# Key parts stored and loaded in another order: pair innermost in memory, part innermost in the key stack

**Profile.** How to read it: one execution, slowest core, us unless ns; L and a number is a source line. 1 busy time by engine, 2 the same in 40 slices (tenths; PEclk the granted TensorE clock), 3 DMA queues, 4 the chain that set the end, 5 groups by cost and what they waited for, 6 DMA issues and landing times. The chain is left out here.

```text
span 3561.2 us, 72479 instructions
## 1 busy us (share of the span) xinstructions
PE 2432.3 (68%) x25784; PEld 1614.6 (45%) x25784; DVE 1897.0 (53%) x2676; ACT 1380.8 (39%) x2793; POOL 564.2 (16%) x324
## 2 busy tenths in 40 slices
PE   5666666664021888888863994377488888886796
PEld 3444444442010566666641552155356666664453
DVE  3332332332987677766746446722266776775444
ACT  2222222221000566666641442122256666664242
POOL 0000000000634000000000992144200000000000
PEclk8788777877555799999975997566589999998798
DMA  6777777775001888888833772100298887883212
GB/s 171 203 206 210 201 206 206 206 205 158 0 23 34 164 159 158 163 160 157 162 84 70 176 175 61 30 15 15 69 166 161 160 164 161 162 165 84 72 64 61
DMA packets 249724, 468.84 MB, mean 132 GB/s; under 512 B 127679, under 2 KB 181999, under 8 KB 237343
## 3 DMA queue, kind: packets, MB, share of 16 engines
q1 hardware_dynamic: 249639, 467.76, 57.6%
HBM read 320.02 MB, written 147.64 MB: 131 GB/s over the span
## 5 line engine op out<-in xcount | busy, mean ns | idle before, releaser
L730 DVE TENSOR_REDUCE xa_mx<-banks 112x2 f32<-112x1000 f32 x768 | 876.5, 1195 | 414.2 <-PE banks L628 413.5
L695 ACT ACTIVATE xa_probs<-banks 125x448 f32<-125x448 f32 x1536 | 728.5, 547 | 354.5 <-PE banks L641 347.3
L628 PE MATMUL banks<-xa_kstack,xa_qstack 98*112 98x500 bf16 x1536 | 491.3, 403 | 148.0 <-DMA xa_qstack<-query_parts 126.8
L641 PE MATMUL banks<-xa_qstack,xa_kstack 98*128 98x112 bf16 (+1 forms) x6144 | 485.4, 216 | 71.2 <-ACT xa_qstack L700 69.2
L641 PEld LDWEIGHTS banks<-xa_qstack,xa_kstack 98*128 98x128 bf16 (+1 forms) x6144 | 383.2, 100 | 218.2 <-ACT xa_qstack L700 110.8
L570 DVE TENSOR_SCALAR kv_kparts<-banks,kv_bk 128x500 bf16<-128x500 f32 x192 | 141.2, 735 | 430.1 <-DMA values<-kv_values 374.0
L661 PE MATMUL banks<-xa_probs,xa_v 125*32 125x112 f32 x12288 | 355.9, 264 | 9.4 <-issue 8.5
L553 ACT ACTIVATE kv_kparts<-banks,kv_bk 128x500 bf16<-128x500 f32 x192 | 130.0, 677 | 590.9 <-PE banks L494 590.9
L494 PE MATMUL banks<-kv_kparts,negb_sb 128*128 128x500 bf16 x384 | 148.6, 477 | 284.7 <-DVE kv_kparts L570 283.9
L1155 DVE TENSOR_TENSOR ex_weighted<-ex_relu,ex_cB 128x448 f32<-128x448 f32 x264 | 175.7, 666 | 250.9 <-ACT ex_relu L1147 227.7
L661 PEld LDWEIGHTS banks<-xa_probs,xa_v 125*32 125x32 f32 x12288 | 293.4, 111 | 31.4 <-issue 12.1
(11 more groups left out here) (213 smaller groups left out, 2358.3 us busy)
## 6 DMA issues: line engine op xcount, KB each, us to landing
key_parts<-kv_kparts SPq DMA_DIRECT2D x512, 140.6 KB, 3.1
xa_kstack<-key_parts SPq DMA_DIRECT2D x128, 562.5 KB, 6.2
values<-kv_values SPq DMA_DIRECT2D x64, 768.0 KB, 5.2
xa_vload<-values SPq DMA_DIRECT2D x64, 768.0 KB, 5.7
kv_ctx<-in_ctxT SPq DMA_DIRECT2D x64, 750.0 KB, 6.9
xa_kstack<-key_parts SPq DMA_DIRECT2D x128, 375.0 KB, 7.5
ex_cB<-expert_weights SPq DMA_DIRECT2D x68, 448.0 KB, 5.6
xa_kstack<-key_parts SPq DMA_DIRECT2D x128, 187.5 KB, 8.4
```

The costliest lines, as they stand in the source:

```text
L628: m = e.matmul(bank[(w + k) % 2 * 2 + j][0:Q, 0:KB], qs[b][:, 2 * dj + j, :], ks[b][:, 2 * dj + j, k * KB:(k + 1) * KB], start=True, stop= ...
L641: m = e.matmul(bank[SCORES + f % 3][0:wide, c % CB * Q:(c % CB + 1) * Q], ks[b][:, :, :].rearrange("p j n -> p (j n)")[:, j * KEYS + c * C ...
L695: e.activation(pt[2 * dj + f % 2][:, f // 2 * CB:(f // 2 + 1) * CB, :], bank[SCORES + f % 3][0:CH, 0:CB * Q].rearrange("p (c q) -> p c q", ...
L730: e.tensor_reduce(mx3[w % 2][:, :, k], banks[0:Q, p:p + 2, 0:KB], AX, ALU.max).then_inc(S["bank_max"], 1)
```

**Starting point.**

| | before |
|---|---|
| time, median of 2 runs | 3562.52 us (3558.55 to 3566.49) |
| the profiled execution's own time | 3562.94 us |
| its span in the profile | 3561.2 us |
| mean granted TensorE clock | 0.822 |
| busy share of the span: PE, PEld, DVE, ACT, POOL | 68%, 45%, 53%, 39%, 16% |
| DMA, 30 to 855 us (keys and values) | share 0.76, 205 GB/s |
| DMA, 1180 to 1870 us (cross attention 0) | share 0.77, 150 GB/s |
| DMA, 2620 to 3270 us (cross attention 1) | share 0.78, 154 GB/s |
| key stores | 512 of 140.6 KB, 3.1 us from issue to landing (median) |
| key loads | 128 each of 562.5, 375.0 and 187.5 KB |
| query loads | 768 of 7.0 KB |

**Reference program.**

```
def _L0_xattn_ref(query, key, value, Wq, bq, Wk, bk, Wv, bv, Wo, bo, temperature):
    Q = (query @ Wq.T + bq).reshape(B, Nq, H, D).transpose(0, 2, 1, 3)
    K = (key @ Wk.T + bk).reshape(B, Nkv, H, D).transpose(0, 2, 1, 3)
    V = (value @ Wv.T + bv).reshape(B, Nkv, H, D).transpose(0, 2, 1, 3)
    scores = jnp.einsum('bhqd,bhkd->bhqk', Q, K) * SCALE
    scores = scores / temperature
    attn = jax.nn.softmax(scores, axis=-1)
    out = jnp.einsum('bhqk,bhkd->bhqd', attn, V)
    out = out.transpose(0, 2, 1, 3).reshape(B, Nq, C)
    return out @ Wo.T + bo
...
x = _layernorm(x + _L0_xattn_ref(x, ctx_1024, ctx_1024, ...), axis=-1)
...
x = _layernorm(x + _L1_xattn_ref(x, ctx_1024, mask_BxS2_bk0, ...), axis=-1)
```

**Patch.** Key parts lie in device memory as [sequence, part, 128 rows, 1500 keys], and the key weights' columns are put in the order (row of the pair, pair) on the host, so that the pair is innermost. The key store of a sequence is one transfer of 128 partitions in place of eight of 16. In the key stack, the row of (row r, product c) is r x 6 + c in place of c x 16 + r. A quad's key load is six transfers of 16 partitions each, six apart, in place of three of 48, 32 and 16 adjacent ones. The query loads stay twelve transfers of 8 partitions, now six apart. The bytes moved are the same.

```
@@ -53,7 +53,7 @@
 KBANKS = KEYS // KB
 CB = CHUNKS // KBANKS
 PROD, PARTS = 6, 3
-K_SECTIONS, Q_PARTS = (3, 2, 1), (0, 0, 0, 1, 1, 2)
+K_PARTS, Q_PARTS = (0, 0, 0, 1, 1, 2), (0, 1, 2, 0, 1, 0)
 SROWS = PR * PROD
 SHIFT_ROW, MASK_ROW = SROWS, SROWS + 1
 STACK = SROWS + 2
@@ -520,15 +520,13 @@
                     load(seq)
                 for seq in range(LAYERS * SEQS):
                     hold(e, S["k_low"], (seq + 1) * KBANKS)
-                    for j in range(PAIRS):
-                        e.dma_start(k_drams[seq // SEQS][seq % SEQS, j // 4].rearrange("(a r) (j n) -> j r a n", a=PARTS, j=4)[j % 4],
-                                    kp[seq % 2][j * PR:(j + 1) * PR, :, :]).then_inc(k_stored[seq % 2], 16)
+                    e.dma_start(k_drams[seq // SEQS][seq % SEQS].rearrange("a p n -> p a n"), kp[seq % 2][:, :, :]).then_inc(k_stored[seq % 2], 16)
                     hold(e, S["v_copied"], (seq + 1) * KBANKS)
                     e.dma_start(v_drams[seq // SEQS][seq % SEQS], vt[seq % 2][:, :]).then_inc(v_stored[seq % 2], 16)
                     if seq + CTX < LAYERS * SEQS:
                         load(seq + CTX)
                 for b in range(2):
-                    hold(e, k_stored[b], LAYERS * SEQS // 2 * 16 * PAIRS)
+                    hold(e, k_stored[b], LAYERS * SEQS // 2 * 16)
                     hold(e, v_stored[b], LAYERS * SEQS // 2 * 16)
 
             @block.tensor
@@ -564,7 +562,7 @@
                 for m in range(STEPS):
                     seq, n = m // KBANKS, m % KBANKS
                     if n == 0 and seq >= 2:
-                        e.wait_ge(k_stored[seq % 2], seq // 2 * 16 * PAIRS)
+                        e.wait_ge(k_stored[seq % 2], seq // 2 * 16)
                         e.wait_ge(v_stored[seq % 2], seq // 2 * 16)
                     e.wait_ge(S["k_ps"], m + 1)
                     e.tensor_scalar(part(m, 0), bank[m % RING][:, 0:KB], bk[layer(m)][:, :], None, ALU.add).then_inc(S["k_high"], 1)
@@ -601,7 +599,7 @@
         k_loaded = [[g.sem(f"k_loaded{i}_quad{r}") for r in range(2)] for i in range(2)]
         q_loaded, v_loaded = [g.sem(f"q_loaded{i}") for i in range(2)], [g.sem(f"v_loaded{i}") for i in range(2)]
         pv_stored = [g.sem(f"key_rows_loaded_pv_stored{i}") for i in range(2)]
-        K_DMAS = 16 * len(K_SECTIONS)
+        K_DMAS = 16 * PROD
         Q_DMAS = 16 * (2 * PROD + 1 + (mask_rows is not None))
 
         def duo(i, w, lag):
@@ -739,16 +737,13 @@
                             ).then_inc(q_loaded[b], 16)
             for c, a in enumerate(Q_PARTS):
                 for h in range(2):
-                    row = c * PR + h * HD
-                    e.dma_start(qs[b][row:row + HD, :, h * SEQ:(h + 1) * SEQ],
+                    e.dma_start(qs[b][h * HD * PROD + c:(h + 1) * HD * PROD:PROD, :, h * SEQ:(h + 1) * SEQ],
                                 q_dram[a].rearrange("(j h d) t -> h d j t", h=2, d=HD)[h][:, :, bass.ds(seq * SEQ, SEQ)]).then_inc(q_loaded[b], 16)
 
         def load_keys(e, seq, b, r):
-            row = 0
-            for n in K_SECTIONS:
-                e.dma_start(ks[b][row:row + n * PR, r * QUAD:(r + 1) * QUAD, :],
-                            k_dram[seq, r][0:n * PR, :].rearrange("r (j n) -> r j n", j=QUAD)).then_inc(k_loaded[b][r], 16)
-                row += n * PR
+            for c, a in enumerate(K_PARTS):
+                e.dma_start(ks[b][c:SROWS:PROD, r * QUAD:(r + 1) * QUAD, :],
+                            k_dram[seq, a].rearrange("(r q m) n -> q r m n", q=2, m=QUAD)[r]).then_inc(k_loaded[b][r], 16)
 
         def load_values(e, seq, b):
             e.dma_start(vl[b][:, :], values_dram[seq]).then_inc(v_loaded[b], 16)
@@ -1745,7 +1740,7 @@
         dram = lambda n, shape, dt=F32: nc.dram_tensor(n, shape, dt, kind="Internal").ap()
         x = [dram(f"x_after{i}", (TOKENS, D)) for i in range(5)]
         qx = [dram(f"query_parts{i}", (PARTS, D, TOKENS), BF16) for i in range(2)]
-        kd = [dram(f"key_parts{i}", (SEQS, 2, PARTS * PR, PAIRS // 2 * KEYS), BF16) for i in range(2)]
+        kd = [dram(f"key_parts{i}", (SEQS, PARTS, D, KEYS), BF16) for i in range(2)]
         vd = [dram(f"values{i}", (SEQS, D, CHUNKS * D)) for i in range(2)]
         pv = [dram(f"attended{i}", (2 * D, 2, TOKENS)) for i in range(2)]
         xT = [dram(f"xT{i}", (D, TOKENS)) for i in range(2)]
@@ -1807,6 +1802,8 @@
         I[f"L1_xattn_{n}T"] = c(a[f"L1_xattn_{n}"])
     for n in ("L0_xattn_WoT", "L0_xattn_bv", "L1_xattn_WoT", "L1_xattn_bv"):
         I[n] = c(I[n].reshape(PAIRS, 2, HD, -1).transpose(1, 0, 2, 3).reshape(I[n].shape))
+    for n in ("L0_xattn_WkT", "L0_xattn_bk", "L1_xattn_WkT", "L1_xattn_bk"):
+        I[n] = c(I[n].reshape(-1, PAIRS, PR).transpose(0, 2, 1).reshape(I[n].shape))
     I["temperature_rows"] = np.repeat(a["L0_xattn_temperature"].reshape(HEADS), HD)
     I["q_scale_rows"], I["k_scale_rows"] = np.repeat(a["L1_attn_q_scale"], HD), np.repeat(a["L1_attn_k_scale"], HD)
     I["router0"], I["router1"] = c(a["L0_ffn_router_w"].T), c(a["L1_ffn_W_gate"])
```

**Effect.** The kernel now needs 5.8% more time.

| | before | after |
|---|---|---|
| time, median of 2 runs | 3562.52 us | 3767.49 us (3766.21 to 3768.77) |
| ratio, 95% interval | | 1.0575 (1.0522 to 1.0628) |
| profiled execution / its span | 3562.94 / 3561.2 us | 3768.77 / 3767.0 us |
| mean granted TensorE clock | 0.822 | 0.795 |

What follows compares the result with a forecast made beforehand. A transfer was taken to bound both stages: key and value stores while keys are made, the keys' transfer ahead of the queries in cross attention. 3562 - 110 (first stage) - 40 (cross attention) = 3412 us, range 3280 to 3560.

Steps and rivals of the forecast that it cites:

- The failed step: Cross attention: six key loads for three delay query issue by 1.25 us, yet the 1.09 us wait shrinks, gaining 40 us.
- The strongest way to a slower end: Queries bound by issue, key store by bytes: first stage gains nothing, second loses 80 us; 3642 us, slower given 0.08.
- the transfer of keys held the queries: Cross attention: key transfer, not issue, holds queries; spreading partitions shortens both; at most 70 us, 40 counted.
- The keys and values: First stage: one key store lets the values store issue 4.3 us earlier; 2.2 us less per sequence, 141 us, 110 counted.
- The ring: Making keys, one sequence between VectorE releases: computing, key store issue, values store landing; 13.22 us to become 11.0.
- the passing of 1,893 KB: First stage: keys and values pass in 7.6 us, 2.1 times a lone 896 KB store's 3.6 us.

**Why the prediction was wrong.**

The kernel took 3767.49 us where 3412 was forecast. The main cause is the price of issuing a load with stepped partitions. With its eight partitions stepped in place of adjacent, one query load's issue holds the queue 696 ns in place of 278, with the same bytes and pieces. There are twelve a sequence, and TensorE's first matmul of the sequence waits for them. With the query loads put back to adjacent rows and all else left as changed, the kernel took 3294.78 us, 473 us less; with the query loads alone stepped, the kernel before went from 3569.9 to 3822.0 us.

TensorE's waits for queries sum to 417.0 us in place of 126.8, 290 of the 411 us by which the two cross attentions grew. The rest goes with TensorE's slower work: 1308 us busy in place of 1162, at a granted clock of 0.83 and 0.82 in place of 0.94 and 0.95. Behind one idle wait of 5.64 us the clock was 0.50, its 1.2 GHz level; behind one of 1.09 us, before, it was 1.00. The forecast had no term for this, and no run separates it from the wait.

- **The failed step: the price of the issues ahead of TensorE's start.** The prediction had six key loads in place of three delay the queries by 1.25 us, as if a stepped issue cost what an adjacent one costs, and it left the twelve query issues at 4.96 us. The six key issues took 3.80 us, 2.55 more than three, and the twelve query issues 10.08 us, 5.12 more; the wait for queries became 5.64 us, where it was to shrink from 1.09. The diff shows the step in both, and no row that the prediction read had a stepped load from which to price it.
- **The strongest way to a slower end was half right.** Its queries bound by their issue are what happened, but at 64 x 1.25 = 80 us it was far too small (412 us were lost behind the first stage), and its other half, a first stage that gains nothing, did not come: that stage gained 206 us. Its end, 3642 us, also lay outside the stated range, which closed at 3560.
- **That the transfer of keys held the queries, and that spread partitions shorten it, was right while the query issues were cheap.** With stepped keys and adjacent queries, TensorE started 1.50 us after the last query issue, where it was 4.86 before, and the kernel was 75 us faster than with both adjacent (3294.78 against 3369.6), where 70 us had been put as the most. Six loads into adjacent partitions, all else as there, cost 365 us more.
- **In the changed kernel that gain is not there.** It too starts 1.61 us after the last query issue, but so did the kernel with stepped queries behind three adjacent key loads (1.63 us): long query issues outlast the landing of the keys either way. Then only the dearer issue of the keys is left. From the first to the last copy of an attended result, stepped keys beside stepped queries took 160 us more (2477.3 against 2317.4).
- **The keys and values were right in mechanism and too small in size.** The ring, from one release of VectorE to the next, was forecast at 11.0 us and measured 9.75 in place of 13.22: 2.53 us of computing, 0.38 us for the one issue, and the rest until the values land. The term that was mis-sized is the passing of 1,893 KB, put at 7.6 us by the rate of a lone store of 896 KB behind an issue of 0.62, and 7.2 us (407.04 to 414.26) with the issue in it. Then 110 us were counted, and the stage ends 206.5 us earlier; with the store and the order in memory alone the kernel took 3369.6 us, 200 us less than before.

How a load's rows are spread decides here how fast its bytes land: into 16 adjacent rows 7.6 us, into 16 rows six apart 3.5 us, in kernels that differ in nothing else. The Trainium skill, "SBUF — State Buffer", the section "Door 1: The DMA port swizzle", states that DMA bandwidth depends on how many of 16 ports the partitions reach. By its table 16 adjacent rows from partition 0 reach four ports; 16 rows six apart from there reach thirteen, which is an estimate worked out from its formula. The two landings agree with it in direction; no run here counts ports.

What a stepped issue spends its time on stays open. The Trainium skill, "Perfetto Trace Analysis", the section "DMA Instruction — HWDGE (DVE, Sync)", says that the profiled window of an issue takes in the wait for the descriptor generator, the generation of the descriptors and the push of a semaphore, and not the moving of data. A generation made slower by the step would fit that; no run here takes the window apart.

**What to carry to other kernels.**

Price a transfer twice: what it takes of the DMA engines, and how long its issue holds the queue; a new access pattern can improve one and spoil the other. Here stepped partitions were worth it for large loads (187.5 KB, 3.5 us to landing in place of 7.6, for about 0.2 us more of the queue) and not for many small ones (7 KB each, 0.42 us more of the queue). Where several loads of a sequence share a queue, find which end releases the consumer: the last landing behind a long transfer, or the last issue. Stepped keys gained 75 us while the landing ended last and lost 160 us once the query issues did. And where a longer wait leaves TensorE idle, look at the granted clock of the work behind it: here it took 146 us more over the two cross attentions.

**What the runs showed of the hardware that was not expected.**

- A query load to partitions two apart and one to partitions six apart hold the queue alike, 697 and 696 ns median, against 278 ns for adjacent ones.
- For key loads of 16 partitions the step takes the issue from 340 to 538 ns. The 7 KB query load pays more for its step (418 ns) than the 187.5 KB key load (198 ns), so the extra doesn't go by bytes.
- The load of query rows that goes right behind the key loads, and that the change doesn't touch, took 432 ns (median) of the queue behind six stepped key loads, and 273 ns behind three or six adjacent ones. It is not so behind every stepped load: the values load behind twelve stepped query loads took 0.37 us, behind adjacent ones 0.36.
- One store of 1,125 KB from 128 partitions held the queue 383 ns, less than the median of the 140.6 KB stores from 16 partitions (607 ns), of which eight did its work.
